# The sum of two square roots moves from VectorE to an accumulating DMA of GpSimd

**Profiler page.** The page is one execution under the profiler, slowest core; times in us unless marked ns, Lnnn a source line. Parts: engine busy times, 40 slices in busy tenths (PEclk is TensorE's granted clock), DMA queues, the critical chain, the costliest instruction groups (busy, mean ns, idle before and its releaser), DMA issues.

```text
span 786.3 us, 10640 instructions
## 1 busy us (share of the span) xinstructions
PE 624.4 (79%) x3513; PEld 360.5 (46%) x3513; DVE 641.4 (82%) x1161; ACT 626.7 (80%) x482; POOL 120.5 (15%) x75
## 2 busy tenths in 40 slices
PE   2636565978897979888889797979788979868997
PEld 1322223544553536354545363636354535455674
DVE  5887998798979697989896969798989796975152
ACT  2223988799979799999997979999999797983631
POOL 2025005000100030103000301020103010304000
PEclk9856556789869799798986979979898697987999
DMA  4004330000000000000000000000000000000000
GB/s 111 0 0 51 84 107 28 14 14 14 14 15 14 14 15 13 14 13 13 13 13 13 13 10 17 9 18 12 15 13 13 0 1 0 1 1 1 1 25 30
DMA packets 13561, 15.08 MB, mean 19 GB/s; under 512 B 2400, under 2 KB 7904, under 8 KB 13536
## 3 DMA queue, kind: packets, MB, share of 16 engines
q1 hardware_dynamic: 12528, 14.23, 7.0%
q10 hardware_dynamic: 1008, 0.53, 0.3%
HBM read 9.50 MB, written 4.19 MB: 17 GB/s over the span
## 4 chain that ended last, share of the span: by engine, by line
PE 41%; ACT 26%; issue 16%; DVE 15%; DMA 1%; SPq 1%; ACTq 0%; DVEq 0%
PE PS L862 14%; ACT X L410 11%; PE PS L845 7%; ACT Z L411 7%; PE PS L870 6%; DVE Z L620 4%; PE PS L886 4%; DVE Z L633 3%; ACT PT L420 3%; PE PS L848 2%; ACT Z L406 2%; ACT L410 2%; ACT L449 1%; PE PS L928 1%; PE PS L939 1%
## 5 line engine op out<-in xcount | busy, mean ns | idle before, releaser
L620 DVE TENSOR_SCALAR_CACHE_REDUCE Z<-PS 128x512 f32<-128x512 f32 (+3 forms) x384 | 195.1, 554 | 67.1 <-PE PS L848 61.8
L862 PE MATMUL PS<-ident,Z 128*128 128x128 f32 x1152 | 202.7, 305 | 43.1 <-ACT PT L420 43.1
L420 ACT ACTIVATE PT<-PS 128x512 f32<-128x512 f32 x288 | 163.6, 602 | 67.8 <-PE PS L870 61.7
L862 PEld LDWEIGHTS PS<-ident,Z 128*128 128x128 f32 x1152 | 157.0, 159 | 81.3 <-ACT PT L420 42.8
L629 DVE TENSOR_TENSOR Z<-Z,X 128x4616 f32<-128x4616 f32 x32 | 178.6, 5588 | 0.0
L845 PE MATMUL PS<-Ks,Qs 64*128 64x512 bf16 (+3 forms) x384 | 147.8, 415 | 25.9 <-DVE Z L620 21.4
L633 DVE TENSOR_TENSOR Z<-Z 128x4616 f32<-128x4616 f32 x32 | 158.6, 4960 | 0.0
L311 POOL TENSOR_TENSOR Dg<-nident,Z 128x1024 bf16<-128x1024 f32 x32 | 70.0, 2188 | 534.4 <-DVE Z L633 534.4
L886 PE MATMUL PS<-PT,Vg 128*18 128x512 f32 (+7 forms) x768 | 110.3, 615 | 42.1 <-DVE yS L640 42.1
L410 ACT ACTIVATE X<-Z,mhalf 128x4616 f32<-128x4616 f32 x32 | 132.3, 4136 | 12.8 <-DVE Z L624 12.6
L411 ACT ACTIVATE Z<-Z,phalf 128x4616 f32<-128x4616 f32 x32 | 132.1, 4128 | 0.0
(11 more groups left out here) (131 smaller groups left out, 358.3 us busy)
## 6 DMA issues: line engine op xcount, KB each, us to landing
Qs<-qk_parts SPq DMA_DIRECT2D x56, 48.0 KB
Ks<-qk_parts SPq DMA_DIRECT2D x56, 48.0 KB
qk_parts<-Z SPq DMA_DIRECT2D x6, 256.0 KB, 3.9
qk_parts<-PT SPq DMA_DIRECT2D x6, 256.0 KB, 3.2
xres<-in_L_attn_x SPq DMA_DIRECT2D x4, 256.0 KB, 5.6
out<-X SPq DMA_DIRECT2D x4, 256.0 KB, 2.3
Qs<-qk_parts SPq DMA_DIRECT2D x28, 32.0 KB
Ks<-qk_parts SPq DMA_DIRECT2D x28, 32.0 KB
```

Source lines behind the costliest of these rows:

```text
L420: nc.scalar.activation(PT[:, u % 2, k, :], PS[:, T0 + k % NTB, :], ACT.Exp, scale=-SIGMA).then_inc(p_ready, 1)
L620: nc.vector.tensor_scalar(Z[:, u, own:own + w], PS[:, Z0 + i % NZB, 0:w], ONE_EPS, None, ALU.max, ALU.min, accum_out=Z[:, u, col:col + 1]) ...
L862: mm(PS[:, bank, o:o + P], Z[:, u, OFF[t] + jt * P:OFF[t] + (jt + 1) * P], ident[:], is_transpose=True, start=(o == 0), stop=True, skip_gr ...
```

**Timings so far.**

- median of 3 runs: 785.48 us (784.08 to 788.32)
- span of the profiled execution: 786.3 us
- TensorE matmul busy: 624.4 us (79%)
- VectorE busy: 641.4 us (82%)
- ScalarE busy: 626.7 us (80%)
- GpSimd busy: 120.5 us (15%)
- sums of roots on VectorE (L629): 32, 5588 ns each, 178.6 us
- squares of the logs on VectorE (L633): 32, 4960 ns each, 158.6 us
- logs on ScalarE (L406): 32, 4057 ns each, 129.7 us
- exponentials on ScalarE (L420): 288, 602 ns each by the page, 163.6 us
- chain that ended last: PE 41%, ACT 26%, issue 16%, DVE 15%

**Task.**

```python
tq, sq = _expmap0_split(q)
tk, sk = _expmap0_split(k)
neg_inner = einsum('bhie,bhje->bhij', tq, tk) - einsum('bhid,bhjd->bhij', sq, sk)
dist = jnp.arccosh(jnp.maximum(neg_inner, 1.0 + 1e-07))
scores = -dist ** 2 / np.sqrt(D)
scores = jnp.where(causal[None, None], scores, -jnp.inf)
attn = jax.nn.softmax(scores, axis=-1) * spike_mask
y = einsum('bhij,bhjd->bhid', attn, v)
```

**Modification.** VectorE's `add_roots` goes. GpSimd waits for the roots of a unit and issues a DMA that adds X to Z in SBUF; the log waits for that DMA, with a semaphore for each of the four units of a group. GpSimd's order is written anew: the sums stand between the diagonals, and the copy of the values behind the last sum of the group. Its loop over groups is unrolled. On ScalarE the log of the second unit of a pair comes behind six of the nine exponentials of the second earlier unit, where it came before all nine.

```diff
+            def sum_roots(g, u):
+                pool.wait_ge(roots_ready, unit(g, u) + 1)
+                nc.gpsimd.dma_start(Z[:, u, 0:FB], X[:, u % 2, :], accum_op=ALU.add,
+                                    max_dma_last_dim=FB).then_inc(root_sum[u], 16)
+
+            def value_rows(g, first=False):
+                if not first:
+                    pool.wait_ge(pv_done, unit(g, 0))
+                nc.gpsimd.tensor_copy(Vg...).then_inc(v_ready, 1)
+
+            def diagonal(g, u, first=False):
+                if u >= 2 or not first:
+                    pool.wait_ge(t_ready, (unit(g, u) - 1) * NB)
+                pool.wait_ge(sq_ready, unit(g, u) + 1)
+                nc.gpsimd.tensor_tensor(Dg[:, u % 2], ...).then_inc(diag_ready, 1)
+
             def pool_group(g, first=False):
-                for u in range(U):
-                    if u == 2:
...
-                    (copy of Vg, then for each unit its Dg)
+                if not first:
+                    diagonal(g - 1, 3)
+                sum_roots(g, 0)
+                sum_roots(g, 1)
+                diagonal(g, 0, first)
+                diagonal(g, 1, first)
+                sum_roots(g, 2)
+                sum_roots(g, 3)
+                value_rows(g, first)
+                diagonal(g, 2)
...
-            with pool.Fori(1, G) as g:
+            for g in range(1, G):
                 pool_group(g)
+            diagonal(G - 1, 3)
...
             def log(g, u):
-                act.wait_ge(sum_ready, unit(g, u) + 1)
+                act.wait_ge(root_sum[u], 16 * g + 16)
...
-                if not end:
-                    log(g, 2 * h + 1)
                 if end:
                     copy_xn2T(0)
                 if not begin:
-                    exps(*prev(g, h)[1], 0, NB, first=first)
+                    exps(*prev(g, h)[1], 0, EXPS, first=first)
+                if not end:
+                    log(g, 2 * h + 1)
+                if not begin:
+                    exps(*prev(g, h)[1], EXPS, NB, first=first)
...
-            def add_roots(g, u):
-                dve.wait_ge(roots_ready, g * U + (u + 1))
-                nc.vector.tensor_tensor(Z[:, u, 0:FB], Z[:, u, 0:FB], X[:, u % 2, :], ALU.add).then_inc(sum_ready, 1)
...
                 if not first:
                     save(*prev2(g, h)[0])
-                if not end:
-                    add_roots(g, 2 * h)
                 if not first:
                     save(*prev2(g, h)[1])
-                if not end:
-                    add_roots(g, 2 * h + 1)
```

More of the change, by code:

```diff
@@ L209, in layer @@
         unit_in, y_summed = sem("unit_in"), sem("y_summed")
-        z_ready, z_used, roots_ready, sum_ready, log_ready, sq_ready, diag_ready, v_ready = (sem(n) for n in (
-            "z_ready", "z_used", "roots_ready", "sum_ready", "log_ready", "sq_ready", "diag_ready", "v_ready"))
+        z_ready, z_used, roots_ready, log_ready, sq_ready, diag_ready, v_ready = (sem(n) for n in (
+            "z_ready", "z_used", "roots_ready", "log_ready", "sq_ready", "diag_ready", "v_ready"))
+        root_sum = [sem(f"root_sum{u}") for u in range(U)]
         t_ready, p_ready, pv_done, o_saved, den_step, y_norm = (sem(n) for n in (
@@ L296, in _ @@
             pool.wait_ge(qkv_used, TT)
-            def pool_group(g, first=False):
-                for u in range(U):
-                    if u == 2:
[L301 to L313, removed]
+            def sum_roots(g, u):
+                pool.wait_ge(roots_ready, unit(g, u) + 1)
+                nc.gpsimd.dma_start(Z[:, u, 0:FB], X[:, u % 2, :], accum_op=ALU.add,
+                                    max_dma_last_dim=FB).then_inc(root_sum[u], 16)
@@ new lines, in value_rows @@
+            def value_rows(g, first=False):
+                if not first:
+                    pool.wait_ge(pv_done, unit(g, 0))
+                nc.gpsimd.tensor_copy(
+                    Vg[:].rearrange("p t u w -> p (t u) w")[:, :, VW:2 * VW],
+                    V9[:].rearrange("p g w -> p (g w)")[:, bass.ds(g * (NT * U * VW), NT * U * VW)].rearrange(
+                        "p (n w) -> p n w", w=VW)
+                ).then_inc(v_ready, 1)
+            def diagonal(g, u, first=False):
+                if u >= 2 or not first:
+                    pool.wait_ge(t_ready, (unit(g, u) - 1) * NB)
+                pool.wait_ge(sq_ready, unit(g, u) + 1)
+                nc.gpsimd.tensor_tensor(
+                    Dg[:, u % 2], nident[:].unsqueeze(1).to_broadcast([P, NT, P]),
+                    Z[:, u, FU:FB].unsqueeze(2).to_broadcast([P, NT, P]), ALU.mult).then_inc(diag_ready, 1)
```

**Effect.** Change in run time: +18.1%.

The changed kernel takes 926.79 us (median, 925.5 to 927.33) against 785.48: a ratio of 1.181, 95% interval 1.174 to 1.188. It is slower by 141 us.

The account below looks back on a forecast made before the run. The prediction took ScalarE and TensorE, by turns, to bound the loop. Later logs cost 4 to 8 us a step, part comes back: 4.3 us over some 15 steps, 65 us, so 850 us; 8 times in 10 between 770 and 960.

Parts of the forecast that it names:

- VectorE's sums are off the path: In the loop, the two sums taken from VectorE, 178.6 us by the page's table, were said to be largely off the path.
- The second log comes when ScalarE has nothing left to wait for: On ScalarE, behind the second unit's sixth exponential, about 430 us, the second log would add most of its 4.07 us.
- The first sum is issued late, behind a diagonal of GpSimd: The first sum, issued behind GpSimd's diagonal ending at 403.8 us, lands near 416; the first log starts 4 to 5 us later.
- A sum lands in about 12 us: Each 2.36 MB transfer was estimated at 12 us, between 9.2 for one pass and 18 with a read of the destination.
- Part comes back: TensorE's work moves ahead and VectorE's squares come earlier, so 4.3 us of 4 to 8 us per step were taken.
- both shifts: The first log 4 to 5 us later and the second adding most of 4.07 us: together 4 to 8 us a step.
- All steps alike: The same loss of 4.3 us was taken over some 15 steps, 65 us in all.
- The other way, 760 us if a sum lands in 9 us: VectorE's relief lets clamps, squares and diagonals run ahead; ScalarE's bin waits shrink a third, 25 us; faster had chance 0.20.

**Why the prediction had the direction right and the size wrong.**

The change is slower by 141 us for two reasons that add up. ScalarE's second log, moved behind six exponentials, costs 60 us by itself: the kernel before with that move alone took 844.57 us, against 784.32 beside it. The sum's transfer costs the other 82 us: it lands 15.8 us or more after its issue, where the sum on VectorE took 5.6. With the late log and the sums left out the kernel took 845.15 us, and with half the columns in each transfer the changed kernel took 846.2, where it takes 926.79 with all of them.

This split holds when the move is counted first. Counted the other way round, the transfer with the log in its old place costs 214 us (998.13), and the late place gives 71 of them back. With half the columns and the log in its old place 12 us of the loss are left (794.35 against 782.16).

The prediction was 850 us, 65 more than before. The measured 926.79 lies inside its range of 770 to 960, but the change is twice the one forecast. Step by step:

- *VectorE's sums are off the path.* Right. Left out altogether, 178.6 us of busy time bring 6 us (778.46 against 784.32). VectorE was the busiest engine of the page, at 82%, but its clamps waited for the scores (9.2 us in two steps) far more than the scores for a clamp (0.9).
- *The second log comes when ScalarE has nothing left to wait for, and adds most of its 4.07 us to a step.* Right in mechanism, and somewhat larger. The move alone makes a step 44.87 us instead of 39.97. In the stretch behind the first log it adds 3.7 us; the other 1.2 lie ahead of the first log, where TensorE ran at 0.72 to 0.79 of full speed in five steps of the kernel with the move, against 0.85 to 0.92 in three steps before, and where the exponentials then come 1.28 us apart.
- *The first sum is issued late, behind a diagonal of GpSimd.* With the late log this did not happen. In a step that begins at 465.08 the roots end at 474.55, the diagonal at 474.72, and the transfer is issued at 474.84; in the other steps of the loop that have such a diagonal ahead it was issued 0.3 to 0.7 us behind the roots. The diagonal comes early because of the log's late place and not because VectorE is free of the sums: it began 7.5 to 9.5 us into the step with the log moved alone and the sums still on VectorE, and 10.9 to 12.8 both in the kernel before and with the sums left out and the log in its old place. With the transfer and the log in its old place it began at 11.0, and there the sum was issued late, 3.4 us behind its roots. In the changed kernel the first log waits 1.4 to 1.9 us in a step of the loop for another reason, the transfer's length.
- *A sum lands in about 12 us.* Too low, though inside the 9.2 to 18 us between which it was taken. A transfer alone takes 15.8, and the second of a pair, issued 8 us behind the first and so while the first is under way, up to 25.3. That the first sum's landing was still nearly right is luck: the prediction puts it 26.9 us into the step and the trace has 25.7, as the issue was put 4.9 us too late and the transfer 3.9 us too short. The Trainium skill, "DMA: Bandwidth & Descriptors", section "Anatomy of one DMA — SWDGE (gpsimd) path", fits a transfer with 2.0 us and bytes at 436 GB/s, which for 2.36 MB is an estimate of 7.4 us. The trace of the changed kernel has twice that, 15.8 us. "Collectives: The Full Stack" of the Trainium skill, section "The bandwidth ceiling: the fold count and why AG ≠ RS ≠ AR", says of ReduceScatter that its add needs two source reads, and that it so runs at about half the rate of AllGather, which copies. No run here has a plain copy of this size beside it; with the byte term doubled the estimate is 12.8 us, and the measurement lies above that too.
- *Part comes back, so of the 4 to 8 us that both shifts cost a step 4.3 stay: 65 us over 15 steps.* This is the step that failed. The two shifts as they were forecast, 4 to 5 us for the first log and most of 4.07 for the second, come to some 8 us, and no row stood behind taking nearly half of that off. Nothing came back: the two add, 4.9 us for the order and 3.9 for the transfer, 8.8 us in a step of the loop. VectorE's relief was taken as a gain, but with the late log and no sum at all the time is 845.15, the same as with the sums on VectorE (844.57). The sum of 8.8 is near the undiscounted 8 partly by luck, since the transfer's part came otherwise than forecast: 1.4 to 1.9 us of wait at the first log, and the rest, as is argued below, through TensorE's clock.
- *All steps alike.* The sum over 15 steps left out the ends. In the first step there are no exponentials of an earlier pair behind which a transfer could hide, and the second log stands still 12.96 us: against the kernel with the late log and no sums that one step is 15.7 us longer, as much as three or four steps of the loop.
- *The other way, 760 us if a sum lands in 9 us.* With half the columns a transfer landed in 8.8 us in the median with the late log and 9.8 with the log in its old place, and no gain came: 846.2 and 794.35 us. With the sums left out the two places took 845.15 and 778.46.

Of the transfer's 4.3 us in a step of the loop, the first log's wait of 1.4 to 1.9 us is seen directly. Most of the rest goes with TensorE's clock: behind the first log it was granted 0.71 to 0.78 of full speed (a mean of 1.2 and 2.4 GHz) in all six stretches read, while with the move alone three of six stretches ran at 0.96 and were 4 us shorter. Behind that log TensorE stood idle for 2.07 and 2.47 us in two steps of the changed kernel, for 0.50 with the move alone in a stretch at 0.96, and for 1.01 in one at 0.77. That this longer idle time behind the waiting log is what keeps the clock down fits these rows, and with half the transfer stretches at 0.96 come back, but it was not varied by itself: this part of the cause is argued, not shown.

**What to carry to other kernels.**

Before work is moved off an engine because it is busy, leave it out and measure: here the busiest engine's sums were worth 0.9%. A result that moves to a DMA comes back later, so compare its landing with the time at which an engine that works in order wants it, in the first and last steps too; and moving the consumer back to shelter the latency has its own price, if the consumer was what filled the waits of that engine. Price each half of such a pair of edits alone.

**What the runs showed of the hardware.**

- An accumulating transfer from SBUF to SBUF of 2.36 MB in fp32 (128 rows of 18,464 bytes) lands 15.8 us after its issue, of 1.18 MB 8.7 us. By these two sizes the difference is 7.1 us for 1.18 MB: 166 GB/s, the data counted once, and about 1.6 us that do not shrink. GpSimd is held 1.29 us by an issue, at either size.
- The transfers did not slow the engines that work in SBUF at the same time: with 103 to 111 GB/s moving in the loop ScalarE's first roots of a unit take 4136 ns, as before (4136), and VectorE's squares 4965 (4960). TensorE's shortest fp32 transpose took 272 ns with the transfers and 272 with the late log alone.
